# Attention of a graph network: weighted sums given out in quarters behind every unit in place of halves behind every second

## The chip, the cores and the metric

The kernel runs on one core of a Trainium2 chip. The metric is device time in microseconds (us), from one launch of the whole program. TensorE (PE) multiplies, VectorE (DVE), ScalarE (ACT) and GpSimd (POOL) do the elementwise work, SyncE (SP) issues most transfers. Each engine works through its own list of instructions in order and meets the others at semaphores.

## The reference

Four layers of a graph network over 1024 nodes of 512 features, with 33,792 directed edges, each layer followed by a layer normalisation of `x + layer(x)`: a graph convolution, a message layer with edge features and a gated update, an attention over the edges, and a neighbour mean. Only the third is touched by the change:

```
q, k, v = split(x @ W); q, k, v to 8 heads of 64 features
aw[e, h] = (q[src[e], h] * 64**-0.5) . k[dst[e], h]
alpha = softmax of aw over the edges of one source node
out[i, h] = sum over edges e of node i: alpha[e, h] * v[dst[e], h]
```

The kernel computes it densely. For a block of 128 source nodes and one head it forms all 1024 logits, takes the smallest of the negated logits over the nodes joined by an edge, exponentiates, multiplies by the number of edges between the two nodes (a count matrix), sums, and multiplies the turned (transposed) result by v.

## The kernel before, in words

A *unit* u is one head (u // 8) and one block of 128 source nodes (u % 8): U = 64 units. Four units make a *set* n = u // 4: half the nodes of one head, 16 sets. For each unit, in this order:

- TensorE, `scores(u)`, L1135: 4 matmuls of 512 columns into two banks of PSUM.
- VectorE, `lowest(u)`, L1644: reads the scores from PSUM, masks and takes the minimum.
- ScalarE, `exps(u)`, L807: the exponential, 128x1024.
- VectorE, `probs(u)`, L1651: times the edge counts, with the row sum.
- TensorE, `turn_probs(u)`, L1144: 8 transposes of 128x128 into two banks, four for each.
- ScalarE, `prob_out(u)`, L815: two copies of the turned blocks from PSUM to SBUF, one for each bank (chunk c = 0, 1: nodes 0 to 511 and 512 to 1023), each counted on the semaphore `s_tout`.

Once the four units of a set are turned, TensorE multiplies them by v: `weigh(n, c)`, L1156, for the two chunks c. One call has 4 blocks b of 128 nodes, and for each block two matmuls of 256 columns with weights of 128x64: one writes the upper 64 partitions of the bank 6 + n % 2, the other the lower 64 (a *pair* below). The 16 matmuls of both chunks and all blocks of one half accumulate in that bank. The last one counts `s_pv`. ScalarE then takes the sum out (`turned_out`, L822), TensorE turns it back (`turn_back`, L1165, two transposes), VectorE scales it (`nodes_out`, L1657 to L1660, which counts `s_att`), and GpSimd adds it to the layer's input (L587).

The order on TensorE is written out by hand in one loop over u. Iteration u issues `scores(u + 1)`, then `turn_probs(u - 2)`, then in every fourth iteration `turn_back`, and then, if u is even, one half of a weighted sum: chunk 0 of set (u - 6) / 4 where u % 4 is 2, chunk 1 of set (u - 8) / 4 where u % 4 is 0. A half is called a *visit* below. After the loop come the last set's second half and the first transposes of the next layer's input (L858), with the last normalisation chain on VectorE beside them (L1684 to L1692) and the next matmuls at L332 to L334.

Late in the attention, from the start of the last head on, GpSimd also splits the weights of the fourth layer in two parts (L523, L528).

Of the kernel before, what the change touches and what calls it, by code (L numbers as in the profile page):

```python
# [38 lines left out]
def gnn_kernel(nc, x, x_t, src_t, dst_t, attr_t, w0, b0, w1h_t, w1e_t, b1, w2_t, b2, wih_t, whh_t,  # L39
# [33 lines left out]
    with ExitStack() as ctx:  # L73
# [252 lines left out]
        def group(g):  # L326

            return g % (2 * KD) // KD, g % KD, g // (2 * KD)
# [525 lines left out]
        def _(pe):  # L854
# [67 lines left out]
            for i in range(NB + 4):  # L922
# [13 lines left out]
                if 2 <= i < NB + 2:  # L936
                    n = i - 2
# [4 lines left out]
                if i >= 4:  # L942
                    n = i - 4
# [75 lines left out]
            for g in range(2 * KD):  # L1019
                c, m = g // KD, g % KD  # L1020
# [3 lines left out]
                f, n = slice(m * P, (m + 1) * P), slice(c * 512, (c + 1) * 512)  # L1024
# [57 lines left out]
            for g in range(4 * KD + NB):  # L1082
                a, m, c = group(g)
# [23 lines left out]
                if g < 4 * KD:  # L1107
                    hi, lo = ((wq_hi, wq_lo), (wk_hi, wk_lo))[a]
                    f, n = slice(m * P, (m + 1) * P), slice(c * 512, (c + 1) * 512)
# [4 lines left out]
                else:  # L1114
                    n = slice((g - 4 * KD) * P, (g - 4 * KD + 1) * P)
# [11 lines left out]
            def scores(u):  # L1127
                h, i = u // NB, u % NB
                if u >= 2:
                    pe.wait_ge(s_low, u - 1)  # L1130
                if i == 0:
                    pe.wait_ge(s_head[h % 2], 64 * (h // 2 + 1))
                for c in range(2):
                    for a in range(2):
                        mm = pe.matmul(ps[:, 2 * (u % 2) + c, :], q_h[h % 2][:, i * P:(i + 1) * P],  # L1135
                                       k_h[h % 2][:, a, c * 512:(c + 1) * 512], start=(a == 0), stop=(a == 1))
                mm.then_inc(s_mm, 1)

            def turn_probs(u):
                pe.wait_ge(s_prob, u + 1)  # L1140
                for b in range(NB):
                    if b % 4 == 0 and u >= 1:
                        pe.wait_ge(s_tout, 2 * u - 1 + b // 4)
                    mm = pe.transpose(ps[:, 4 + b // 4, (b % 4) * P:(b % 4 + 1) * P],  # L1144
                                      logit[u % 3][:, b * P:(b + 1) * P], ident[:])
                    if b % 4 == 3:
                        mm.then_inc(s_tr, 1)

            def weigh(n, c):
                h = n // 2  # L1150
                if c == 0 and n >= 2:
                    pe.wait_ge(s_att, n - 1)
                pe.wait_ge(s_tout, 8 * n + 7 + c)
                for b in range(4):
                    for a in range(2):
                        mm = pe.matmul(ps[a * DH:(a + 1) * DH, 6 + n % 2, 0:2 * P], v_s[:, 4 * c + b, h * DH:(h + 1) * DH],  # L1156
                                       prob_t[n % 2][c][:, b, a * 2 * P:(a + 1) * 2 * P], start=(c == 0 and b == 0),
                                       stop=(c == 1 and b == 3))
                if c == 1:
                    mm.then_inc(s_pv, 1)  # L1160

            def turn_back(n):
                pe.wait_ge(att_out, n + 1)
                for g in range(2):
                    mm = pe.transpose(ps[:, 6 + n % 2, (2 + g) * P:(3 + g) * P], att_t[:, n % 2, g * P:(g + 1) * P], ident[:])  # L1165
                mm.then_inc(att_mm, 1)
            U = H * NB
            scores(0)
            for u in range(U + 3):
                if u + 1 < U:  # L1170
                    scores(u + 1)
                if 2 <= u < U + 2:
                    turn_probs(u - 2)
                if u >= 11 and u % 4 == 3:
                    turn_back((u - 11) // 4)
                if 6 <= u < U + 6 and u % 4 == 2:
                    weigh((u - 6) // 4, 0)
                if u >= 8 and u % 4 == 0:
                    weigh((u - 8) // 4, 1)
                if u == U:  # L1180
                    turn_back(U // 4 - 2)
# [16 lines left out]
            pe.wait_ge(s_low, U)  # L1198
            turn_third(0)
            weigh(U // 4 - 1, 1)  # L1200
            turn_third(1)
            turn_back(U // 4 - 1)
# [583 lines left out]
```

## Time and profile before

| | |
|---|---|
| median of 3 runs | 1028.5 us (1025.94 to 1031.17) |
| profiled execution, own time | 1029.98 us |
| its span | 1028.2 us |
| TensorE busy | 952.4 us, 93% |
| VectorE busy | 784.1 us, 76% |
| ScalarE busy | 611.0 us, 59% |
| GpSimd busy | 406.2 us, 40% |
| attention, first scores to the last weighted sum | about 752 to 945 us of the span |

The span is what the profiler saw between the first and the last instruction of one execution. Busy time of TensorE is modelled at its ends, since matmuls are pipelined; starts of instructions are the safer numbers. A line such as L1156 is line 1156 of the kernel. "PEld" is TensorE's loading of weights, which can run beside a matmul. A releaser in brackets is what ended the idle time before an instruction.

### The profile page before, as it was taken

Reading aid. Unit: us, or ns where it says so; the run is one execution under the profiler, and the core shown is the slowest. Engines: PE = TensorE matmul, PEld = TensorE weight load, DVE = VectorE, ACT = ScalarE, POOL = GpSimd, SP = SyncE. Lnnn points to the kernel's source line nnn. Section 1 sums busy time; section 2 is a strip of 40 time slices with the busy share of each in tenths; the row PEclk is TensorE's granted clock in tenths of the full one; section 3 lists DMA queues with packets and bytes.
Section 4 is the critical chain, followed back from the end, with each engine's and each line's share of the span. In section 5 each row is a group of like instructions: output and inputs, shape, how many; then the busy total and the mean of one; then the engine's idle time right before and its main releaser. Section 6 shows DMA issues by size and latency. Waiting matters only on the chain.

```text
span 1028.2 us, 17256 instructions
## 1 busy us (share of the span) xinstructions
PE 952.4 (93%) x4706; PEld 720.4 (70%) x4707; DVE 784.1 (76%) x1454; ACT 611.0 (59%) x950; POOL 406.2 (40%) x407
## 2 busy tenths in 40 slices
PE   5887996999999999999799999999989999998997
PEld 2445884776777777777575888888857777776886
DVE  7797754888999989988653977683368888898675
ACT  2475434888898999989514033243477767775410
POOL 1543004777777777777322312233000000072160
PEclk9897998999999999999989999999999999999999
DMA  7005236888888888888432000028653322204001
GB/s 287 2 1 218 105 120 184 281 268 288 290 269 259 263 263 259 265 258 260 141 132 102 1 1 1 1 103 327 205 162 84 83 63 62 62 1 164 1 31 51
DMA packets 62579, 152.12 MB, mean 148 GB/s; under 512 B 8240, under 2 KB 25392, under 8 KB 62256
## 3 DMA queue, kind: packets, MB, share of 16 engines
q1 hardware_dynamic: 41392, 82.08, 24.6%
q0 software_dynamic: 21120, 69.22, 21.5%
q8 instruction: 33, 0.54, 0.2%
q14 instruction: 34, 0.28, 0.1%
HBM read 130.30 MB, written 20.97 MB: 147 GB/s over the span
## 4 chain that ended last, share of the span: by engine, by line
PE 55%; POOL 20%; issue 9%; DVE 7%; DMA 4%; ACT 4%; ACTq 0%; DVEq 0%; SPq 0%; POOLq 0%; PEldq 0%
POOL arena L546 20%; PE ps L332 7%; PE ps L334 7%; PE ps L333 7%; PE ps L1123 6%; PE ps L1135 6%; PE ps L1156 5%; PE ps L1144 5%; DMA arena<-messages_dram,src_i 4%; DVE arena L1376 3%; PE ps L876 2%; PE ps L933 2%; PE ps L1234 1%; PE ps L1227 1%; PE ps L858 1%
## 5 line engine op out<-in xcount | busy, mean ns | idle before, releaser
L546 POOL DMA_INDIRECT arena<-messages_dram,src_i x264 | 253.0, 958 | 141.3 <-issue 136.7
L1527 DVE SCALAR_TENSOR_TENSOR msg_lo<-ps,msg_hi 128x1024 fp32r<-128x1024 f32 x132 | 161.5, 1223 | 8.6 <-ACT msg_hi L728 1.3
L719 ACT ACTIVATE ps<-arena 128x1024 f32<-128x1024 f32 x132 | 135.6, 1027 | 43.8 <-DMA arena<-messages_dram,src_i 30.4
L728 ACT ACTIVATE msg_hi<-ps 128x1024 fp32r<-128x1024 f32 x132 | 133.8, 1013 | 0.9 <-PE ps L981 0.9
L981 PE MATMUL ps<-w1e_hi,attr_hi 128*128 128x512 f32 x264 | 109.5, 415 | 19.0 <-ACT ps L719 16.4
L996 PE MATMUL ps<-msg_hi,oh_edge 128*128 128x512 f32 x264 | 104.7, 396 | 2.7 <-DVE msg_lo L1527 1.9
L981 PE MATMUL ps<-w1e_lo,attr_hi 128*128 128x512 f32 x264 | 104.2, 395 | 0.0
L981 PE MATMUL ps<-w1e_hi,attr_lo 128*128 128x512 f32 x264 | 104.1, 394 | 0.0
L996 PE MATMUL ps<-msg_lo,oh_edge 128*128 128x512 f32 x264 | 103.0, 390 | 0.0
L1644 DVE CUSTOM_DVE_ANT_0 arena<-ps,arena 128x1024 f32<-128x1024 f32 x64 | 78.1, 1221 | 25.3 <-PE ps L1135 18.7
L815 ACT ACTIVATE arena<-ps 128x512 f32<-128x512 f32 x128 | 69.6, 598 | 45.0 <-PE ps L1144 45.0
L587 POOL TENSOR_TENSOR arena<-arena 128x256 f32<-128x256 f32 x14 | 11.4, 811 | 203.4 <-DVE arena L1660 203.4
L1651 DVE SCALAR_TENSOR_TENSOR arena<-arena 128x1024 f32<-128x1024 f32 x64 | 80.9, 1264 | 12.5 <-ACT arena L807 12.4
L981 PEld LDWEIGHTS ps<-w1e_hi,attr_hi 128*128 128x128 f32 x264 | 49.9, 189 | 51.9 <-issue 34.6
L1498 DVE TENSOR_TENSOR attr_lo<-arena,attr_hi 128x256 fp32r<-128x256 f32 x132 | 55.9, 424 | 30.1 <-ACT attr_hi L713 28.4
L1135 PE MATMUL ps<-k_h,q_h 128*128 128x512 f32 x256 | 75.6, 418 | 2.5 <-ACTq L323 1.8
L807 ACT ACTIVATE arena<-arena,low 128x1024 f32<-128x1024 f32 x64 | 73.7, 1154 | 0.2 <-DVE low L1644 0.2
L1144 PE MATMUL ps<-ident,arena 128*128 128x128 f32 x512 | 66.7, 273 | 2.8 <-DVE arena L1651 2.8
L1144 PEld LDWEIGHTS ps<-ident,arena 128*128 128x128 f32 x512 | 59.1, 140 | 13.2 <-DVE arena L1651 5.8
L1492 DVE TENSOR_SCALAR oh_edge<-node_h,rel 128x128 fp32r<-128x128 f16 x264 | 65.2, 300 | 0.0
L1156 PE MATMUL ps<-arena 128*64 128x256 f32 x512 | 62.3, 385 | 0.8 <-ACT arena L815 0.8
L996 PEld LDWEIGHTS ps<-msg_hi,oh_edge 128*128 128x128 f32 x264 | 49.5, 188 | 19.0 <-issue 8.7
(305 smaller groups left out, 2001.3 us busy)
## 6 DMA issues: line engine op xcount, KB each, us to landing
arena<-in_attr_t_dram SPq DMA_DIRECT2D x132, 128.0 KB, 3.9
queries_keys_dram<-stage SPq DMA_DIRECT2D x16, 512.0 KB, 5.3
k_h<-queries_keys_dram SPq DMA_DIRECT2D x16, 512.0 KB, 6.8
arena<-messages_dram,src_i POOLq DMA_INDIRECT x264, 4.0
counts_dram<-arena SPq DMA_DIRECT2D x1, 4096.0 KB, 13.0
turned_counts_dram<-arena SPq DMA_DIRECT2D x8, 512.0 KB, 2.8
arena<-counts_dram SPq DMA_DIRECT2D x1, 4096.0 KB, 15.2
q_h<-queries_keys_dram SPq DMA_DIRECT2D x16, 256.0 KB, 5.2
```

What stands on the lines that cost most here:

```text
L546: pool.indirect_dma_start(out=gath[:, u, j * D:(j + 1) * D], out_offset=None, in_=p_dram, in_offset=bass.IndirectOffsetOnAxis(ap=src_i[:, ...
L719: act.activation(pair(u), gath[:, u % SLOTS, :], ACT.Copy).then_inc(seeded, 1)
L728: act.activation(msg_hi[:, u % PAIRS, :], pair(u), ACT.Relu).then_inc(hi_set, 1)
L807: act.activation(logit[u % 3], logit[u % 3], ACT.Exp, bias=low[:, u:u + 1], scale=-1.0).then_inc(s_exp, 1)
L981: mm = pe.matmul(half(u, j), a[:, u % PAIRS, of], w[:], start=False, stop=False, skip_group_check=True)
L996: mm = pe.matmul(agg_bank(b), oh_edge[:, u % PAIRS, j, :], part[:, u % PAIRS, j * D:(j + 1) * D], start=False, stop=False, skip_group_chec ...
L1135: mm = pe.matmul(ps[:, 2 * (u % 2) + c, :], q_h[h % 2][:, i * P:(i + 1) * P], k_h[h % 2][:, a, c * 512:(c + 1) * 512], start=(a == 0), sto ...
L1144: mm = pe.transpose(ps[:, 4 + b // 4, (b % 4) * P:(b % 4 + 1) * P], logit[u % 3][:, b * P:(b + 1) * P], ident[:])
L1156: mm = pe.matmul(ps[a * DH:(a + 1) * DH, 6 + n % 2, 0:2 * P], v_s[:, 4 * c + b, h * DH:(h + 1) * DH], prob_t[n % 2][c][:, b, a * 2 * P:(a ...
L1527: dve.scalar_tensor_tensor(msg_lo[:, u % PAIRS, :], pair(u), 0.0, msg_hi[:, u % PAIRS, :].bitcast(F32), ALU.max, ALU.subtract).then_inc(lo ...
L1644: dve.tensor_tensor_reduce(out=logit[u % 3], in0=ps[:, 2 * (u % 2):2 * (u % 2) + 2, :].rearrange("p a n -> p (a n)"), in1=no_edge[:, u % N ...
L1651: dve.scalar_tensor_tensor(logit[u % 3], logit[u % 3], 1.0, cnt[:, u % NB, :], ALU.mult, ALU.mult, accum_out=den[:, u:u + 1]).then_inc(s_p ...
```

## The change

`weigh` takes a range of blocks, and the loop calls it with two blocks in place of four, in every iteration in place of every second, for the sets 0 to 13. Which quarter comes where: chunk 0, blocks 0 and 1 where u % 4 is 2; chunk 0, blocks 2 and 3 where it is 3; chunk 1, blocks 0 and 1 where it is 0; chunk 1, blocks 2 and 3 where it is 1. The sets 14 and 15 keep their halves and their places.

```diff
-            def weigh(n, c):
+            def weigh(n, c, blocks=range(4)):
                 h = n // 2
                 if c == 0 and n >= 2:
                     pe.wait_ge(s_att, n - 1)
                 pe.wait_ge(s_tout, 8 * n + 7 + c)
-                for b in range(4):
+                for b in blocks:
                     for a in range(2):
...
-                if c == 1:
+                if c == 1 and b == 3:
                     mm.then_inc(s_pv, 1)
...
-                if 6 <= u < U + 6 and u % 4 == 2:
+                if 6 <= u < U - 2:
+                    if u % 4 >= 2:
+                        weigh((u - 6) // 4, 0, range(u % 4 * 2 - 4, u % 4 * 2 - 2))
+                if 8 <= u < U:
+                    if u % 4 < 2:
+                        weigh((u - 8) // 4, 1, range(u % 4 * 2, u % 4 * 2 + 2))
+                if u >= U - 2 and u % 4 == 2:
                     weigh((u - 6) // 4, 0)
-                if u >= 8 and u % 4 == 0:
+                if u >= U and u % 4 == 0:
                     weigh((u - 8) // 4, 1)
```

## Rows read from the trace of the kernel before

**Rows 1.** The page: busy time, share of the span and instructions of each engine.

```profile
PE 952.4 (93%) x4706; PEld 720.4 (70%) x4707; DVE 784.1 (76%) x1454; ACT 611.0 (59%) x950; POOL 406.2 (40%) x407
```

**Rows 2.** Stretches of the attention: columns as the first line says.

```profile
core 0: us, PE busy (x) PEld busy (x) DVE busy (x) ACT busy (x) POOL busy (x), PEclk, DMA share, GB/s
762.91:768.74 5.83, 5.73 (x34) 3.92 (x32) 5.83 (x13) 5.33 (x8) 0.00 (x0) 1.00 0.31 113
768.74:925.03 156.29, 156.29 (x1107) 117.41 (x1107) 138.49 (x255) 115.32 (x176) 26.39 (x26) 1.00 0.28 62
925.03:945.50 20.47, 17.86 (x139) 12.34 (x139) 16.95 (x36) 13.11 (x23) 6.48 (x5) 1.00 0.34 126
```

**Rows 3.** Chain of waits over a cycle: start us, us, what.

```profile
797.66 1.88 PE ps L1156 x16
799.54 1.13 PE ps L1135 x4
800.66 0.87 PE ps L1144 x8
801.54 0.93 PE ps L1135 x4
...
807.22 0.22 PE ps L1165 x2
```

**Rows 4.** Timeline of TensorE, single matmuls: start us, us, engine, line, operation.

```profile
803.27 0.44 PE L1156 MATMUL ps<-arena 128*64 128x256 f32 x2
803.54 0.60 PE L1156 MATMUL ps<-arena 128*64 128x256 f32 x4
804.83 0.39 PE L1156 MATMUL ps<-arena 128*64 128x256 f32 x2
805.48 0.40 PE L1135 MATMUL ps<-k_h,q_h 128*128 128x512 f32 x1
806.18 0.27 PE L1144 MATMUL ps<-ident,arena 128*128 128x128 f32 x1
...
807.16 0.27 PE L1165 MATMUL ps<-ident,arena 128*128 128x128 f32 x1
807.50 0.39 PE L1135 MATMUL ps<-k_h,q_h 128*128 128x512 f32 x1
808.96 0.27 PE L1144 MATMUL ps<-ident,arena 128*128 128x128 f32 x1
809.16 0.44 PE L1156 MATMUL ps<-arena 128*64 128x256 f32 x2
```

**Rows 5.** Timeline of the fill.

```profile
765.30 1.22 DVE L1644 CUSTOM_DVE_ANT_0 arena<-ps,arena 128x1024 f32<-128x1024 f32 x1
767.59 1.22 DVE L1644 CUSTOM_DVE_ANT_0 arena<-ps,arena 128x1024 f32<-128x1024 f32 x1
767.72 0.85 PEld L1144 LDWEIGHTS ps<-ident,arena 128*128 128x128 f32 x8 [0.39 <-DVE arena L1651]
```

**Rows 6.** Timeline of the steady cycle.

```profile
805.20 0.40 ACT L822 ACTIVATE arena<-ps 128x256 f32<-128x256 f32 x1
```

**Rows 7.** Timeline of the tail; in brackets the idle time before and its releaser.

```profile
930.80 1.49 PEld L1156 LDWEIGHTS ps<-arena 128*64 128x64 f32 x16 [0.27 <-DVE arena L1660]
933.09 1.09 PE L1144 MATMUL ps<-ident,arena 128*128 128x128 f32 x8 [0.34 <-DVE arena L1651]
935.38 1.09 PE L1144 MATMUL ps<-ident,arena 128*128 128x128 f32 x8 [0.98 <-DVE arena L1651]
936.00 1.22 DVE L1651 SCALAR_TENSOR_TENSOR arena<-arena 128x1024 f32<-128x1024 f32 x1 [0.67 <-ACT arena L807]
940.93 1.95 PE L1156 MATMUL ps<-arena 128*64 128x256 f32 x16 [0.78 <-ACT arena L815]
942.09 0.55 DVE L1692 TENSOR_SCALAR arena<-arena,mv,rstd 128x512 f32<-128x512 f32 x1
942.81 0.66 PE L858 MATMUL ps<-ident,arena 128*128 128x128 f32 x4
```

## The prediction

> **What bounds the kernel now.** I read the page first: TensorE is busy 952.4 of 1028.2 us [rows 1]. That is an average over stages, and its ends are modelled, so I went to the stage that the change touches, the attention, and cut it into three stretches [rows 2]. The reader is to see there: in the fill (762.91 to 768.74) VectorE is busy for the whole 5.83 us; from the first weighted sum to the start of the 28th (768.74 to 925.03) TensorE is busy for all of 156.29 us while VectorE has 17.8 us free and ScalarE 41 us; in the tail (925.03 to 945.50) TensorE has pauses. TensorE's granted clock is 1.00 of full speed, the 2.4 GHz level, in all three.
>
> Next the chain of waits over one cycle of the steady part [rows 3]. It consists of TensorE alone: 16 matmuls of a weighted sum 1.88 us, 4 of scores, 8 transposes 0.87, 4 of scores, 8 transposes. The same four score matmuls take 1.13 us right behind a weighted sum and 0.93 behind transposes. So before any theory, a visit to the weighted sums costs more than its matmuls.
>
> The single matmuls [rows 4] give the parts. Pitch of the weighted sums: the second pair of matmuls starts at 803.54 and the eighth at 804.83, six steps, 0.215 us a pair. Scores: from the second at 805.48 to the transpose behind the fourth at 806.18 is three steps, 0.235 each. Transposes: 806.18 to 807.16 is nine steps, 0.109 each. The pauses are what is over:
> - Leaving: last pair 804.83, second score matmul 805.48, that is 0.65; without a pause 0.215 + 0.235 = 0.45. Over: 0.20.
> - The same scores behind a transpose: 807.16 to 807.50 is 0.34 = 0.109 + 0.235. Over: nothing.
> - Entering: last transpose 808.96, first pair 809.16, 0.20 against 0.109. Over: 0.09. First pair to second, 803.27 to 803.54, 0.27 against 0.215. Over: 0.055.
>
> A visit thus costs 0.20 + 0.09 + 0.055 = 0.35 us beside its matmuls, whatever their number. Check: two units now take 8 pairs 1.72 + 8 scores 1.88 + 16 transposes 1.74 + one visit 0.35 = 5.69 us, and every fourth unit adds two transposes of the turning back, 0.22 [rows 3]. From the first visit (behind unit 6) to the 28th (behind unit 60) lie 27 such double units and 13 turnings back: 27 x 5.69 + 13 x 0.22 = 156.5, where the stretch is 156.29 [rows 2]. The stretch is explained to 0.2 us with TensorE alone; nothing in it waits for another engine for more than a tenth or two.
>
> **The change part by part.** Removed: 28 visits of 16 matmuls (two halves of each of the sets 0 to 13, at u = 6, 8, ..., 60). Added: 56 visits of 8 matmuls, one in each of the iterations u = 6 to 61. The matmuls are the same 448 with the same operands, banks and start and stop marks; 0 us for them. Sets 14 and 15 stay as they are.
>
> *Visits.* 28 more, each 0.35 us by the rows above, all on the engine that sets the end of the stretch: 28 x 0.35 = 9.7 us. An iteration becomes 4 x 0.235 + 8 x 0.109 + 4 x 0.215 + 0.35 = 3.02 us where the mean of two was 2.85. Bounds, since no row shows a visit of four pairs: if the pauses don't come again for a quarter (nearest row: scores behind transposes, no pause) 0; if only the leaving is paid 5.6; if the whole is paid 9.7. I take the whole, because the pauses are the same at each visit, and the visit that starts at 940.93, with other transposes behind it, has the same 1.88 us to the next matmul at 942.81 as the one from 803.27, whose scores start 1.88 later by the chain [rows 3, 7]. That speaks for something between the two kinds of matmul and not for a semaphore.
>
> Here a rule of the Trainium skill bears on the change, and against it: TensorEngine Tiling (Array Packing), Key Properties, says that going from one tiling mode of the array to another drains TensorE, where changing the tile within a mode does not. The weighted sums use the array as two tiles of 128x64 (the two matmuls of a pair start nearly together), the rest uses all of it, so each visit is two such switches. The trace agrees, with 0.145 us on the way in and 0.20 on the way out. By this rule the sum has 56 more switches; by the row of scores behind transposes alone it would have none.
>
> *Waits.* A quarter repeats the waits of its half (for the copies of the turned block, s_tout; for the chunk of the first half also s_att). The second quarter's are met by the first's. Queued behind such a wait on TensorE are the next unit's scores. The turned copies that they want are already demanded by the transposes right ahead in the same iteration, so they end nothing late: 0 us. The signal s_pv now comes from the quarter at u = 4n + 9 instead of the half at u = 4n + 8. Behind it ScalarE takes the sum out (L822) after the exponential of unit 4n + 10. In the trace L822 starts at 805.20, ends at 805.60, and the second transpose of the turning back that needs it starts at 807.16, so the first at 807.05 [rows 4, 6], 1.45 us later. In the new rhythm the half of a visit that stood between them (about 0.9 us) is gone, so some 0.6 us is left: 0 us, and up to 13 x 0.3 = 4 us if ScalarE were to run that much later than I think. Below nothing it can't be: TensorE doesn't wait there now.
>
> *Fill.* The first visit stays at 768.75. Up to there VectorE sets the pace, 2.29 us from one unit's minimum to the next's (765.30 to 767.59), and TensorE's weight loads wait 0.39 us ahead of the transposes [rows 5]. From unit 6 on TensorE is the slower one before as after (2.85 or 3.02 against 2.29 plus 0.2 for the per-set part), so a quarter at u = 7 fills no idle time: 0 us.
>
> *VectorE, ScalarE, GpSimd and the queues.* They get more slack (VectorE is busy 138.49 / 54 = 2.56 us a unit [rows 2], of 3.02). GpSimd's splitting of the last weights, which begins with head 7, comes no later against the units. DMAs move with their units. None is on the path: 0 us.
>
> *Tail.* TensorE's waits there are 0.10 (0.27 less the usual 0.17) at 930.80, 0.34 at 933.09 and 0.98 at 935.38, all for VectorE [rows 7], because VectorE, held up while GpSimd worked, came to the last two units late. With 3.02 us an iteration it is on time, and these 1.4 us can be given back. But a second chain runs beside: ScalarE takes unit 63's exponential only after the copies of unit 61, which follow TensorE's transposes at 933.09; VectorE has to wait 0.67 for that exponential at 936.00, and from there it goes over the last set sums to the normalised block at 942.09 + 0.55 = 942.64, 0.17 us before TensorE turns that block at 942.81 [rows 7]. Of TensorE's waits this chain can get back only those up to 933.09, 0.10 + 0.34 = 0.44; the 0.98 lies behind. Bounds 0.44 and 1.4 back; I take 0.7, nearer to the second chain, since it ends last.
>
> Sum: + 9.7 - 0.7 = + 9.0 us. The profiled execution took 1029.98 us, of which the span is 1028.2 and 1.8 lies around it; with the change 1039.0. It was 1.5 us above the median of the three runs shown, 1028.5, so the median comes to **1037.5 us**.
>
> **The rivals.**
> *A visit is cheaper when it is short.* If the weights of the next kind are loaded ahead during the last matmuls, the 0.20 of leaving, or the 0.145 of entering, is not paid anew. The Trainium skill (TensorE: Matmul & The Clock Gate, Step-by-step: what each phase is for) says that TensorE's queue pulls weight loads ahead of matmuls in flight; that is a rule by which the switch could hide. For it: scores behind transposes have no pause. Against it: the same queue had 16 matmuls in which to do so and didn't. Price: entering only 28 x 0.145 - 0.7 = + 3.4, leaving only 5.6 - 0.7 = + 4.9, neither - 0.7. So 1028 to 1033.5.
> *Faster.* The pause is a wait for ScalarE's copies and not a switch: the present rhythm is uneven (one iteration 1.8, the next 3.9 us), and the visit comes just as the copies end. Then an even rhythm takes off the pauses of the 28 visits there are, 28 x 0.35 = 9.8, and the tail's 0.7: 1018 us. It decides if the copies end less than a visit's half before it. Against it: the pause is equal to a hundredth from one visit to the next, and more than half of it comes on leaving, where no copy is waited for.
> *Slower than forecast.* ScalarE's turned_out comes late for the turning back, up to + 4, or TensorE's clock falls to its 1.2 GHz level in a stretch, where each unit of 3.02 us would take up to 3 us more. Against the latter: it stayed at 1.00 in the tail too, where TensorE was busy for 17.86 of 20.47 us [rows 2]. 1041 to 1045.
> *It doesn't do what it says:* the counts of matmuls per visit follow from the code, so I give this nothing.
>
> **How the numbers follow.** Forecast (whole visits paid, + 7.5 to + 10) 0.77; cheaper visits 0.12; faster 0.04; slower still 0.07. A change of 0.5%, 5.1 us, is about what a measurement of this kernel can tell from none. Slower by more takes the forecast, the last rival and 0.02 of the cheaper visits: 0.86. The rest of those, 0.10, is within it; faster 0.04. The range reaches down to 1032, into the second rival, and up to 1041, where the last begins.
>
> **What would show it.** Right: in the chain one iteration of 3.02 us, 12.3 us over four (11.59 now), TensorE still busy for all of it; the scores always 1.13 behind a quarter; the stretch from the first visit to the quarter at u = 61 about 168.5 us; the same stage behind the attention. Wrong: scores of 0.93 behind a quarter, or TensorE waiting for L822 or L815 within the cycle, or a clock under 1.00.

## The result and the profile after

The changed kernel takes 1037.47 us in the median of 6 runs (1035.46 to 1040.14), the one before 1029.51 us in 6 runs (1025.94 to 1031.72). The ratio is 1.0076, 95% interval 1.0061 to 1.0091: slower by 8.0 us, interval 6.3 to 9.4 us. The forecast was 1037.5 us, and slower.

First the page of the changed kernel, the busy times; then two units of its chain of waits, and a turning back (start us, us, what):

```profile
PE 961.5 (93%) x4706; PEld 719.5 (70%) x4707; DVE 785.7 (76%) x1454; ACT 613.7 (59%) x950; POOL 404.3 (39%) x407
...
796.85 1.01 PE ps L1156 x8
797.86 1.12 PE ps L1135 x4
798.99 0.87 PE ps L1144 x8
799.86 1.01 PE ps L1156 x8
800.87 1.12 PE ps L1135 x4
801.99 0.88 PE ps L1144 x8
...
805.89 0.22 PE ps L1165 x2
```

TensorE has 4706 matmul records, as many as in [rows 1]. It is busy for 9.1 us more, and that is no more work: the end of a matmul is modelled, so a pause shorter than its modelled tail counts as busy. The chain shows where the pauses are. Every visit is now 8 records in 1.01 us where 16 took 1.88 [rows 3]: twice 1.01 is 0.14 more. And every group of scores takes about 1.12, the longer of the two values that it had before. From the first visit to the scores of unit 62 and from there to the first transposes of the next layer (columns as in [rows 2]), first the changed kernel, then the one before. The pieces of work are the same but for one: the last quarter of set 13, 0.86 us of matmuls, lies in the first stretch before the change and in the second after it.

```profile
766.21:933.30 167.09, 166.74 (x1116) 116.15 (x1115) 143.68 (x257) 119.11 (x178) 28.90 (x27) 1.00 0.26 58
933.30:949.73 16.43, 14.41 (x110) 10.10 (x109) 12.65 (x31) 11.87 (x20) 2.54 (x4) 1.00 0.26 89
```

```profile
768.75:926.91 158.16, 158.16 (x1124) 118.46 (x1123) 140.36 (x255) 117.16 (x178) 28.27 (x27) 1.00 0.28 61
926.91:942.81 15.90, 13.29 (x103) 9.57 (x101) 13.87 (x33) 11.14 (x19) 4.60 (x4) 1.00 0.27 96
```

The steady part grew by 8.93 us, the tail by 0.53, with that quarter in it; the fill ahead (16.67 us from the first scores to the first visit) and the 85.36 us behind are the same in both. From the first scores to the end it is 285.54 us against 276.10: 9.4 us more. The granted clock is 1.00 in all four stretches.

The single matmuls of one visit and the first scores behind it:

```profile
799.79 0.44 PE L1156 MATMUL ps<-arena 128*64 128x256 f32 x2
...
800.49 0.39 PE L1156 MATMUL ps<-arena 128*64 128x256 f32 x2
800.80 0.50 PE L1135 MATMUL ps<-k_h,q_h 128*128 128x512 f32 x1
801.14 0.39 PE L1135 MATMUL ps<-k_h,q_h 128*128 128x512 f32 x1
```

Four pairs from 799.79 to 800.49, then 0.31 us to the first scores. In [rows 4] a last pair starts at 804.83 and the second scores at 805.48; here the last pair starts at 800.49 and the second scores at 801.14. The pause on leaving is the same to a hundredth, behind half as many matmuls. So is the one on entering: the last transpose starts at 799.59 and the first pair at 799.79, 0.20 later as in [rows 4].

One thing was not forecast. Timeline of the last head in the changed kernel, where GpSimd splits weights:

```profile
925.60 5.80 POOL L528 TENSOR_TENSOR wc_lo<-arena,wc_hi 128x512 fp32r<-128x512 f32 x3
925.71 2.25 DVE L1657 SCALAR_TENSOR_TENSOR arena<-arena 128x1024 f32<-128x1024 f32 x1
...
928.02 0.86 PEld L1144 LDWEIGHTS ps<-ident,arena 128*128 128x128 f32 x8 [0.79 <-DVE arena L1657]
928.02 1.09 PE L1144 MATMUL ps<-ident,arena 128*128 128x128 f32 x8 [0.35 <-DVE arena L1657]
```

VectorE's operation with two inputs from SBUF, 1.22 us otherwise, took 2.25 while GpSimd worked, and TensorE came late to its next transposes. From the visit at 925.47 to the next at 929.27 are 3.80 us, where an iteration with a turning back takes 3.23: 0.57 us lost. This is the only such wait in the steady part; the kernel before has one of 0.14 us.

### The profile page after: what moved, and what is told of

It is laid out like the page before. It is cut to its first block, busy times and chain, and to the rows that moved or that the text cites. A ratio compares the mean times of both kernels' runs of the same rounds, so it can differ in the third digit from the quotient of the medians.

```text
span 1035.1 us, 17268 instructions
## 1 busy us (share of the span) xinstructions
PE 961.5 (93%) x4706; PEld 719.5 (70%) x4707; DVE 785.7 (76%) x1454; ACT 613.7 (59%) x950; POOL 404.3 (39%) x407
## 4 chain that ended last, share of the span: by engine, by line
PE 60%; POOL 17%; issue 7%; DVE 7%; DMA 5%; ACT 4%; ACTq 0%; DVEq 0%; SPq 0%; POOLq 0%; PEldq 0%
POOL arena L546 16%; PE ps L332 7%; PE ps L334 7%; PE ps L333 7%; PE ps L1123 6%; PE ps L1135 6%; PE ps L1156 6%; PE ps L1144 5%; DMA arena<-messages_dram,src_i 4%; PE ps L981 3%; DVE arena L1382 2%; PE ps L876 2%; PE ps L996 2%; PE ps L933 2%; PE ps L1240 1%
## 5 line engine op out<-in xcount | busy, mean ns | idle before, releaser
L815 ACT ACTIVATE arena<-ps 128x512 f32<-128x512 f32 x128 | 69.4, 595 | 51.9 <-PE ps L1144 51.9
L1135 PE MATMUL ps<-k_h,q_h 128*128 128x512 f32 x256 | 76.2, 420 | 2.5 <-ACTq L323 1.8
L1156 PE MATMUL ps<-arena 128*64 128x256 f32 x512 | 68.5, 391 | 0.8 <-ACT arena L815 0.8
L1144 PE MATMUL ps<-ident,arena 128*128 128x128 f32 x512 | 66.7, 273 | 2.0 <-DVE arena L1657 1.8
L1144 PEld LDWEIGHTS ps<-ident,arena 128*128 128x128 f32 x512 | 59.1, 140 | 12.5 <-DVE arena L1657 4.6
L1135 PEld LDWEIGHTS ps<-k_h,q_h 128*128 128x128 f32 x256 | 43.1, 188 | 32.0 <-issue 21.5
```

## The experiments

Theory A: a visit to the weighted sums costs TensorE 0.35 us beside its matmuls, because it changes from using the whole array to using it in two halves and back, and the change adds 28 visits. The rivals stand in the expectations. The spans from the first scores to the end, which leave out how the stages ahead vary, were as follows; the medians of the kernel before that ran beside the experiments lay between 1028.9 and 1030.1 us.

| kernel | visits of sets 0 to 13 | first scores to end, us | median, us |
|---|---|---|---|
| before | 28 | 276.10 | 1029.51 |
| changed | 56 | 285.54 | 1037.47 |
| quarters for chunk 0 alone | 42 | 280.14 | 1035.41 |
| both chunks in one visit | 14 | 284.28 | 1038.88 |
| whole array, halves | 28 | 266.92 | 1020.16 |
| whole array, quarters | 56 | 266.97 | 1021.00 |

**Half a dose.** Edit against the changed kernel:

```diff
-                if 8 <= u < U:
-                    if u % 4 < 2:
-                        weigh((u - 8) // 4, 1, range(u % 4 * 2, u % 4 * 2 + 2))
...
-                if u >= U and u % 4 == 0:
+                if u >= 8 and u % 4 == 0:
                     weigh((u - 8) // 4, 1)
```

> Only chunk 0 is given out in quarters (iterations u % 4 of 2 and 3); chunk 1 stays one half at u % 4 == 0. 14 more visits than before instead of 28. Theory A (each visit to the weighted sums costs 0.35 us of pauses on TensorE): half of the change's cost, 14 x 0.35 = 4.9 us, less up to 0.7 given back in the tail: 4 to 5 us above the kernel before; visits of 16 matmuls still 1.88 us apart from the next scores, those of 8 matmuls 1.01. Rival B (what costs is the rhythm, a visit in every iteration): little or nothing while one iteration in four is free of a visit, under 2 us above before.

Measured: ratio 1.0048 (1.0031 to 1.0064), + 5.3 us between the medians, and + 4.04 us in the span of the table, which is 4.73 in the steady part, for 14 x 0.35 = 4.9 by the theory, less 0.68 in the tail. The cost goes with the number of visits, and the rival's forecast, under 2 us, fell: that an iteration in four is free of a visit saves nothing more.

**Fewer visits.** Edit against the kernel before:

```diff
-                if u >= 8 and u % 4 == 0:
-                    weigh((u - 8) // 4, 1)
+                if 6 <= u < U - 2 and u % 4 == 2:
+                    weigh((u - 6) // 4, 1)
+                if u >= U and u % 4 == 0:
+                    weigh((u - 8) // 4, 1)
```

> The opposite direction: for sets 0 to 13 both chunks are given out in one visit of 32 matmuls at u % 4 == 2, so 14 visits fewer than before. Theory A: 14 x 0.35 = 4.9 us below the kernel before, if VectorE and ScalarE bear an iteration of 5.6 us; four iterations take 11.58 - 0.35 x 2 + 0.35 = 11.2 us in the steady part. Rival B (rhythm): an even rhythm is better or the same, so a lumpier one is slower than before: with no scores for 5 us VectorE runs dry, TensorE waits for it ahead of the transposes, 0 to 10 us above before.

Measured: ratio 1.0072 (1.0049 to 1.0095), slower. Here theory A missed by 13 us in the span of the table: it had 4.9 less, and there were 8.2 more. The rival's forecast held. Waits of this kernel in its steady part (engine line, waited for: us in total, times, longest us):

```profile
DVE arena L1646 <- PE ps L1144: 20.4, 12, 2.3
DVE arena L1653 <- ACT arena L807: 5.2, 12, 0.4
PEld ps L1144 <- DVE arena L1653: 11.9, 24, 0.8
...
PEld ps L1135 <- DVE low L1646: 3.9, 13, 0.4
```

During the visit of 32 records, 3.6 us, VectorE runs dry (20.4 us in 12 sets); then it is late for two of the next three units, and TensorE's weight loads wait for it. Four units take 12.1 us instead of 11.58. The cost of a visit had not gone away, a larger one had come: how long VectorE can go on without TensorE. So "as few visits as possible" doesn't follow; the halves sit between two costs.

**The same order of visits without a part of the array.** Both kernels, each pair of matmuls replaced by one with weights over the whole array. The sums computed are others than the attention's. The matmul records of a visit halve, and each still takes 0.215 us:

```diff
-                    for a in range(2):
-                        mm = pe.matmul(ps[a * DH:(a + 1) * DH, 6 + n % 2, 0:2 * P], v_s[:, 4 * c + b, h * DH:(h + 1) * DH],
-                                       prob_t[n % 2][c][:, b, a * 2 * P:(a + 1) * 2 * P], start=(c == 0 and b == 0),
-                                       stop=(c == 1 and b == 3))
+                    mm = pe.matmul(ps[:, 6 + n % 2, 0:2 * P], v_s[:, 4 * c + b, h // 2 * P:(h // 2 + 1) * P],
+                                   prob_t[n % 2][c][:, b, 0:2 * P], start=(c == 0 and b == 0),
+                                   stop=(c == 1 and b == 3))
```

> Order of the kernel before; each pair of 128x64-weight matmuls of 256 columns is replaced by one matmul with weights of 128x128 and 256 columns, so the weighted sums never use a part of the array (it computes other sums than the attention's; its time alone counts). Theory A with its cause, a switch between the array used as a whole and in two halves: the pauses go, a visit of 8 matmuls takes 8 x 0.215 = 1.72 us with no pause before or after, the scores behind it 0.93 in the chain; 32 x 0.35 = 11 us below before, less what VectorE then holds up (it is busy 2.56 us a unit, TensorE 2.67). Rival C (the pause comes with the semaphore waits or the change of data, not with the shape): the pauses stay, time as before.

> The same replacement (other sums than the attention's) in the order of the changed kernel, quarters in every iteration. Theory A with the switch as its cause: no difference to e3, within 1 us, since 28 more visits without a switch cost nothing. Rival C: about 9 us above e3, as the changed kernel stands above the one before.

Measured: 0.9896 (0.9870 to 0.9922) with halves, 0.9905 (0.9888 to 0.9921) with quarters; in the span of the table 9.2 us less than before, and the two apart by 0.05 us. Without the pauses of its 32 visits the halves had 11.1 us to win, and won 9.2. The rest is lost where TensorE comes to wait for other engines. Its waits for VectorE sum to 2.0 us in the halves and 1.9 in the quarters. Of these 1.3 are in the tail of the kernel before as well (0.34 and 0.98, [rows 7]), so there a pause taken out wins next to nothing (the tail went from 15.90 to 15.78 us); the 0.7 are new, in the last head:

```profile
PE ps L1144 <- DVE arena L1650: 1.3, 2, 1.0
...
PE ps L1155 <- DVE arena L1659: 0.7, 1, 0.7
```

(waits of the kernel with halves: waited for, us in total, times, longest us). The chain of the one with quarters:

```profile
802.38 0.87 PE ps L1155 x4
803.25 0.91 PE ps L1135 x4
804.16 0.87 PE ps L1144 x8
805.04 0.22 PE ps L1164 x2
805.25 0.87 PE ps L1155 x4
806.12 0.92 PE ps L1135 x4
```

A visit is 4 x 0.215 = 0.86 us and nothing else, and the scores behind it are down from 1.12 to 0.92. The semaphore waits, their places, the data's types and the banks are those of the changed kernel; what differs is the shape of the weights, and with it that one matmul stands for two. Twenty-eight more visits cost 0.05 us once the array is used as a whole. This rules out the waits and the rhythm as the cause. It does not part the switch from the narrow weights as such: no kernel was run that stays with weights of 64 columns on both sides of a border.

**Waits of the second quarters left out.**

```diff
-                if c == 0 and n >= 2:
-                    pe.wait_ge(s_att, n - 1)
-                pe.wait_ge(s_tout, 8 * n + 7 + c)
+                if blocks[0] == 0:
+                    if c == 0 and n >= 2:
+                        pe.wait_ge(s_att, n - 1)
+                    pe.wait_ge(s_tout, 8 * n + 7 + c)
```

> The changed kernel, in which the second quarter of each chunk does not repeat the semaphore waits that the first quarter has already passed. Theory A (the pause belongs to the switch of the array's use): nothing changes, iterations of 3.01 us and the same from the first scores to the end, 285.5 us. Rival C (a wait instruction ahead of the visit makes the pause on the way in, 0.145 us): the 28 second quarters start 0.145 us earlier, 4 us less in all, and iterations with u % 4 of 1 and 3 shorter than those of 0 and 2.

Measured in a single run: 285.57 us from the first scores to the end against 285.54, iterations of 3.01 us in all four places (3.23 with the turning back). A wait that is already met costs TensorE nothing here. (The run's time, 1041.2 us, is 3.7 above the changed kernel's median; its attention began at 753.8 us instead of 749.5.)

**What the tail gave back.** GpSimd's splitting of the last weights replaced by memsets, in both kernels (the last layer's weights are zero, its output another):

```diff
-            split(wn_s, wn_hi, wn_lo)
-            split(wc_s, wc_hi, wc_lo)
+            for hi, lo in ((wn_hi, wn_lo), (wc_hi, wc_lo)):
+                for k in range(KD):
+                    half_done(pool.memset(hi[k][:].bitcast(F32), 0.0))
+                for k in range(KD):
+                    pool.memset(lo[:, k, :].bitcast(F32), 0.0).then_inc(w_split, 1)
```

> The kernel before, with GpSimd's splitting of the last layer's weights (during the last head) replaced by memsets that read nothing; the last layer's weights are then zero and its output is not the reference's. Theory A's term for the tail: VectorE's operations with two inputs from SBUF are held up while GpSimd reads too; without that TensorE's waits in the tail (0.10, 0.34 and 0.98 us) shrink: from the scores of unit 62 to the first transposes of the next layer 15.9 us becomes 14.5 to 15.3. Rival (the tail's waits come from the order of work alone): 15.9 us as before.

> The same replacement in the changed kernel (output not the reference's either). Theory A: the one wait of TensorE during the last head (0.57 us, between the visits of units 58 and 59) goes; the tail from the scores of unit 62, 16.4 us, hardly changes; the difference between the changed kernel and the one before, from the first scores to the end, is 28 x 0.347 = 9.7 us plus what the even rhythm does to an undisturbed tail, 9.5 to 10.5. Rival: 0.57 stays.

A single run each, from the scores of unit 62 to the next layer's first transposes, halves and then quarters (columns as in [rows 2]):

```profile
926.21:941.43 15.22, 13.22 (x102) 9.60 (x101) 12.38 (x31) 10.94 (x19) 1.47 (x2) 1.00 0.29 96
```

```profile
934.34:950.78 16.44, 14.40 (x110) 10.08 (x109) 12.59 (x31) 11.88 (x20) 1.47 (x2) 1.00 0.27 91
```

With halves the tail went from 15.90 to 15.22 us, with quarters it stayed (16.43, 16.44). So 0.68 us of the old tail was GpSimd holding up VectorE, and that is what the changed kernel got back. The kernel with quarters for chunk 0 alone, which keeps the splits and is later with its units, has a tail of 15.22 us too. VectorE's operation stayed at 1.22 to 1.23 us in both, and the wait of 0.57 us in the steady part went as expected. From the first scores to the end the two are at 275.30 and 284.99, apart by 9.69 us: 28 visits of 0.346. The even rhythm itself gives nothing back: the undisturbed tails differ by 1.22 us, one quarter with its pauses (0.86 + 0.35 = 1.21).

**A version meant to win.** The turned probabilities as weights, v moving, one visit for each unit, no turning back; VectorE scales the sums right out of PSUM:

```diff
+                for c in range(2):
+                    for b in range(4):
+                        mm = pe.matmul(ps[:, 6 + n % 2, j * DH:(j + 1) * DH], prob_t[n % 2][c][:, b, j * P:(j + 1) * P],
+                                       v_s[:, 4 * c + b, h * DH:(h + 1) * DH], start=(c == 0 and b == 0),
+                                       stop=(c == 1 and b == 3))
...
-                if u >= 11 and u % 4 == 3:
-                    turn_back((u - 11) // 4)
...
+                if u >= 4:
+                    weigh_unit(u - 4)
```

> A version meant to be faster: the turned probabilities are the weights (128x128) and v the moving side (64 columns), so the sums of one unit are 8 matmuls that write nodes by features. No use of half the array, no turning back (two transposes and ScalarE's copy of each set fall away), one visit per unit. Theory A: no pause at a visit; 8 matmuls at the pace of the transposes, 0.109 us each, that is 0.87 us; an iteration 0.94 + 0.87 + 0.87 = 2.68 us against 2.90 on average before, over 58 iterations 12 us less: 1017 to 1020, and VectorE, 2.56 us a unit, is close behind and may take 1 to 2 of it. Rival C (pauses come with the semaphore waits or the change of data): 58 visits with 0.35 us each, iteration 3.03 us, 1036 or more.

Measured: ratio 1.0387 (1.0363 to 1.0410), 39.6 us slower, far from both forecasts. Its weighted sums (durations ns, min/median/max):

```profile
L1147 PEld LDWEIGHTS ps<-arena x1024: 190/192/192, 763.3 to 985.2; 128*128 128x128 f32 x171
L1147 PE MATMUL ps<-arena x1024: 222/275/275, 763.4 to 985.2; 128*128 128x64 f32 x171
```

There are 1024 records for the 64 x 8 = 512 matmuls of the code. A matmul on f32 operands appears as two passes, each with its weight load; a transpose and a matmul on the fp32r tiles (L1135) as one. The weight loads of 128 columns follow each other every 0.112 us, twice for each matmul: 16 x 0.112 = 1.79 us a unit where I had 0.87. That is also how the code's 8 matmuls in a half are the 16 records in [rows 3]. The visits had no pause: behind the last transpose (802.79) the first sum starts at 802.90, the pitch of a transpose. That speaks for theory A once more, but the sums done in this way cost more than the pauses did.

**A fourth logit buffer.** Was it the buffer that VectorE lacked in the merged visits? `lowest(u)` waits until unit u - 3 is turned; with a fourth buffer in SBUF, until u - 4 is:

```diff
-            logit = [at(kb, 4) for kb in (64, 164, 168)]
+            logit = [at(kb, 4) for kb in (64, 164, 168, 104)]
...
-                if u >= 3:
-                    dve.wait_ge(s_tr, 2 * u - 4)
+                if u >= 4:
+                    dve.wait_ge(s_tr, 2 * u - 6)
```

> The merged visits (both chunks in one visit of 32 matmul records, 14 visits fewer than before), now with a fourth logit buffer in free SBUF, so that the minimum of unit u has to wait for the transposes of unit u - 4 and no longer of u - 3. Theory A plus 'merged visits lost because VectorE stood still during the long visit, for want of a free logit buffer': TensorE's waits of e2 go, four units take 11.2 us, 14 x 0.35 = 4.9 us below the kernel before, 1023 to 1026. Rival D (VectorE stands still for want of scores, of which there are banks for two units only): no better than e2, 1035 to 1039.

> The kernel before with the fourth logit buffer alone. Theory A: TensorE is the bound throughout the steady part and waits for nobody there, so the buffer brings nothing but up to 1.4 us in the tail: 1027 to 1029.5. Rival D the same.

> The changed kernel with the fourth logit buffer. Theory A: the price of the 28 visits stays, so 9 to 10 us above the halves with four buffers. Rival (quarters lose because each visit, however short, holds up VectorE by the buffer it waits for): the difference to the halves shrinks to under 5 us.

Measured: merged 1.0079 (1.0065 to 1.0093), halves 1.0007 (0.9996 to 1.0019), quarters 1.0091 (1.0074 to 1.0108); spans 284.29, 276.12 and 285.56 us, each within 0.02 of its kernel with three buffers. Waits of the merged one:

```profile
DVE arena L1653 <- ACT arena L807: 17.0, 12, 1.4
PEld ps L1144 <- DVE arena L1653: 11.9, 24, 0.7
DVE arena L1646 <- PE ps L1135: 8.6, 12, 1.3
```

VectorE no longer waits for the transposes (L1144) but for the scores (L1135) and then for ScalarE, and TensorE's weight loads wait the same 11.9 us. The scores have banks for two units, and during a long visit none are made. The buffer was not the limit, and rival D's forecast held; that the two banks are the limit is read from these waits, as no kernel with more of them was run. In the kernels with halves and quarters TensorE is the bound and the buffer changes nothing, as expected.

No kernel of these computes the attention faster than the one before.

## Why the prediction was right, and where it was off

*The price of a visit.* Forecast 0.35 us, whole, for a quarter as for a half. Measured 9.69 / 28 = 0.346 where GpSimd does not disturb it, and entering and leaving show up in the trace of the changed kernel as they did in [rows 4]. The rival by which a short visit is cheaper, chance 0.12, fell. Four iterations take 12.27 us where 12.3 was forecast, and TensorE is busy for 166.74 of the steady part's 167.09 us. The check that the forecast made first, that the stretch in [rows 2] adds up from pitches and pauses of TensorE alone, is what bore it.

*The cause.* The forecast called it a switch in the use of the array. The pair of kernels on the whole array bears it out: pauses gone, 28 visits for 0.05 us. The rule of the Trainium skill (TensorEngine Tiling (Array Packing), Key Properties), that a change of tiling mode drains TensorE, agrees with the trace, which has 0.145 us going in and 0.20 coming out. The Trainium skill's other rule, that weight loads are pulled ahead of matmuls in flight (TensorE: Matmul & The Clock Gate, Step-by-step: what each phase is for), agrees with it inside a visit, where the loads of the next pair start beside the pair ahead of them. Behind the last pair, at 804.83 [rows 4], the first weights of the scores are loaded only 0.31 us later (kernel before; in brackets the idle time ahead of the loads):

```profile
805.15 0.76 PEld L1135 LDWEIGHTS ps<-k_h,q_h 128*128 128x128 f32 x4 [0.39 <-issue]
```

*The tail.* Forecast 0.7 back, between 0.44 and 1.4; measured 1.21 - 0.53 = 0.68. The size was a choice between two bounds, so that it came to 0.02 of it is luck. The reason was right in part: it was GpSimd's hold-ups, as said; without them an iteration of 3.01 us gives nothing back.

*The step that missed.* "GpSimd ... comes no later against the units ... None is on the path: 0 us." It was on the path once: 0.57 us in the steady part, against 0.14 before. The stretch to the quarter at u = 61, forecast as about 168.5 us, is 169.08. Sum of the terms: 28 x 0.347 = 9.7, + 0.43 for this wait, - 0.68 in the tail = 9.45, and the span of the table has 9.44. The forecast had 9.0.

*The counts.* "16 matmuls" of a visit are 16 records; the code issues 8, each in two passes. No term of the sum hung on it, as it was made from starts of records; the forecast of the experiment by unit did, and missed by some 50 us.

*Fill, waits, queues.* 0 us each, and the fill is the same 16.67 us; no wait for L822 or L815 came up within the cycle.

*From the span to the median.* 9.4 us in the traces and 8.0 in the medians (6.3 to 9.4). The forecast added 9.0 us to a median of three runs, 1028.5; over six runs the median is 1029.51, and the change added 8.0. The two misses of 1.0 us cancel, so the agreement with the median to 0.1 us is luck. How far one execution can stray: in the thirteen kernels profiled, whose stages ahead of the attention are the same, the first scores came between 749.5 and 754.4 us.

*The other rivals.* Faster by an even rhythm fell (the rhythm was even, the pauses stayed). Slower still fell too: the clock stayed at 1.00 in the attention, and ScalarE was not late within the cycle.

## What to carry to other kernels

When an engine is busy all the time, ask what cutting its work in smaller portions costs at each border. Here one more visit, in and out, cost 0.35 us where the use of the array changes, and nothing where it does not. The trace shows such a price: compare the pitch of single instructions inside a group with the gap to the next group, since the busy share hides it. Give matmuls that use part of the array out in as few groups as the engines behind bear, and ask what those live on meanwhile: here, by the waits, on scores, of which PSUM holds two units. Time what a change costs over the span that it touches; the stages ahead of it varied by half of what was to be seen (4.9 us of 9.4).

## What the runs showed of the hardware

- A change between matmuls over the whole array and pairs of 128x64 costs 0.145 us on the way in and 0.20 on the way out, at the 2.4 GHz level, for 4 pairs as for 8.
- A matmul with f32 operands is two records; 256 moving columns take 0.215 us a record, whether over the whole array or as a pair of halves side by side. With weights of 128 columns and 64 moving columns it takes 0.112 us, no less than a transpose with 128 moving columns (0.109).
- VectorE's operation with two inputs from SBUF rose from 1.22 to as much as 2.25 us beside GpSimd's splits (2.29 in the kernel before). With memsets on GpSimd instead it stayed at 1.22 to 1.23, TensorE's wait of 0.57 us for it in the steady part was gone, and the tail of the kernel with halves was 0.68 us shorter.
